# Sedenion product with three products for two outputs, signs turned in the weights, and the x projection ahead of the gather in state 6

**Trace summary.** How to read it: one execution, slowest core, us unless ns; L and a number is a source line. 1 busy time by engine, 2 the same in 40 slices (tenths; PEclk the granted TensorE clock), 3 DMA queues, 4 the chain that set the end, 5 groups by cost and what they waited for, 6 DMA issues and landing times. The chain is left out here.

```text
span 725.4 us, 10579 instructions; the slowest of 8 cores (721.3 to 725.4 us)
## 1 busy us (share of the span) xinstructions
PE 636.0 (88%) x3759; PEld 511.9 (71%) x3759; DVE 522.7 (72%) x834; ACT 388.6 (54%) x759; POOL 411.9 (57%) x281
## 2 busy tenths in 40 slices
PE   8998698779788978896677679699999999999998
PEld 4674475557556745664455556498999999999997
DVE  6798999899989989998999995684334243333334
ACT  2766667776777669667766654453403133123143
POOL 3199899789988997998899873662000000000000
PEclk9999899899899989998965779989999999999999
DMA  8256656366555646465667610400000000000000
GB/s 178 52 122 113 103 102 116 70 88 95 110 84 83 107 89 100 78 109 96 144 146 139 118 25 1 99 1 1 1 13 13 1 13 2 13 13 1 14 3 23
DMA packets 38692, 48.65 MB, mean 67 GB/s; under 512 B 7152, under 2 KB 37872, under 8 KB 38384
## 3 DMA queue, kind: packets, MB, share of 16 engines
q1 hardware_dynamic: 35520, 44.36, 33.5%
q10 hardware_dynamic: 3120, 3.62, 1.6%
HBM read 45.90 MB, written 2.06 MB: 66 GB/s over the span
## 5 line engine op out<-in xcount | busy, mean ns | idle before, releaser
L909 POOL TENSOR_TENSOR drive<-du,brow 128x1152 f32<-128x1152 f32 x95 | 250.9, 2643 | 9.4 <-DMA brow<-rows_dram 9.4
L1010 DVE TENSOR_TENSOR_SCAN hst<-far,carry,drive 128x384 f32<-128x384 f32 x160 | 154.9, 1001 | 2.3 <-ACT far L717 2.2
L717 ACT ACTIVATE far<-delta,aneg 128x384 f32<-128x384 f32 x192 | 110.8, 583 | 61.0 <-DVE hst L1010 56.8
L500 PE MATMUL gather<-ident,prod 128*128 128x128 f32 x864 | 125.5, 297 | 19.5 <-ACT gather L717 19.3
L500 PEld LDWEIGHTS gather<-ident,prod 128*128 128x128 f32 x864 | 112.4, 154 | 29.3 <-issue 22.0
L1407 PE MATMUL wps<-xm,weights 128*128 128x144 f32 x768 | 128.7, 291 | 0.8 <-POOL tpm L1335 0.8
L1311 POOL TENSOR_SCALAR trs<-tmv 96x3 f32<-96x3 f32 x16 | 4.5, 284 | 206.0 <-DVE tmv L1621 205.4
L884 POOL TENSOR_TENSOR prod<-hst,crow 128x384 f32<-128x384 f32 x96 | 97.5, 1016 | 39.9 <-DVE hst L1010 22.0
L1407 PEld LDWEIGHTS wps<-xm,weights 128*128 128x128 f32 x768 | 107.8, 192 | 3.3 <-issue 1.4
L495 PE MATMUL cps<-low,pick_r 128*128 128x384 f32 x96 | 52.7, 549 | 48.8 <-DVE prod L1000 48.8
L1000 DVE TENSOR_TENSOR prod<-hst,cps 128x768 f32<-128x768 f32 x96 | 89.1, 928 | 4.5 <-issue 2.9
(11 more groups left out here) (224 smaller groups left out, 1164.9 us busy)
## 6 DMA issues: line engine op xcount, KB each, us to landing
brow<-rows_dram SPq DMA_DIRECT2D x96, 192.0 KB, 4.2
crow<-crows_dram SPq DMA_DIRECT2D x96, 192.0 KB, 4.2
out_dram<-x_a SPq DMA_DIRECT2D x8, 144.0 KB, 1.7
weights<-wmm_dram ACTq DMA_DIRECT2D x1, 1024.0 KB, 7.7
weights<-wkt_dram ACTq DMA_DIRECT2D x1, 1024.0 KB, 7.9
x_a<-x_dram SPq DMA_DIRECT2D x1, 936.0 KB, 8.5
out_dram<-x_b SPq DMA_DIRECT2D x8, 72.0 KB, 2.0
weights<-wmt_dram ACTq DMA_DIRECT2D x1, 512.0 KB, 6.7
```

Of the source, the lines that this page charges most:

```text
L500: return nc.tensor.matmul(gather_flat[:, bass.ts(b, P)], src[:, b % ND, bass.ts(b // ND, P)], ident[:], is_transpose=True, start=(s == 0 a ...
L717: nc.scalar.activation(decay[m], delta[:, par, m, :], ACT.Exp, scale=aneg[:, m, s:s + 1]).then_inc(decayed.sem, 1)
L909: nc.gpsimd.tensor_tensor(drive[:, t % RING], du[:], brow[:, t % RING, :].unsqueeze(1).broadcast_to([P, ND, TC]), ALU.mult).then_inc(drive ...
L1010: nc.vector.tensor_tensor_scan(hst[:, s % RING, m, :], decay[m], drive[:, s % RING, m, :], carry[:, s, m:m + 1] if n.off else 0.0, ALU.mul ...
```

**Old kernel.**

| | us |
|---|---|
| time, median of 3 runs (725.78 to 727.38) | 727.02 |
| the profiled execution's own time | 727.2 |
| its span, slowest core | 725.4 |
| TensorE busy in the span | 636.0 (88%) |
| VectorE busy | 522.7 (72%) |
| GpSimd busy | 411.9 (57%) |
| ScalarE busy | 388.6 (54%) |
| TensorE busy in 100 to 400 us (layer 0) | 245.6 of 300 |
| VectorE busy in 100 to 400 us | 281.8 of 300 |
| GpSimd busy in 100 to 400 us | 269.7 of 300 |
| TensorE busy in 500 to 700 us (layer 1, steps) | 199.9 of 200 |
| L1407, products of the windows, share of the chain that ended last | 20% |

**Computes.**

```python
def layer0(x):                       # per image, L = 48 * 48 tokens, 384 inner channels, 16 states
    xin, z = split(einsum(x_hwc, in_proj_w))
    u = silu(depthwise_conv3x3(xin))
    dt_low, B, C = split(u @ x_proj_w.T)
    delta = softplus(dt_low @ dt_proj_w.T + dt_proj_b)
    h_t = exp(delta_t * A) * h_(t-1) + (delta_t * u_t) * B_t     # for each of 16 states
    y = sum over states(h_t * C_t) + u * D
    out = out_proj(layernorm(y) * silu(z));  fused = fuse(out)
    return x + instance_norm(fused)

def layer1(x):
    xw = windows(layer_norm(x))      # 16 positions of a window = 16 components i
    # SED_TABLE[i, j, k] is 0, 1 or -1, and not 0 only for j = i ^ k
    y[k] = sum over i of sign[i][k] * xw[i] @ w_sed[i ^ k]       # 16 outputs k, w_sed 16 x 192 x 192
    x = x + gelu(y) @ proj_w + proj_b
    return x + fc2(gelu(fc1(layer_norm(x))))
```

**Patch.** In layer 1, for outputs 2g and 2g + 1 with g of 1 to 7, the two products each that the pair (x[2p], x[2p+1]) takes with two 128 x 128 weights become three: one of a sum or difference of the inputs that both outputs share, and one for each output with a sum or difference of the weights. GpSimd forms the sums of weights (`wsum`) and of inputs (`xsum`) during the head. ScalarE makes sign-turned copies of two weight arrays (`wkm`, `wtm`) before the head, in place of sign-turned inputs (`tpm`) that GpSimd made for each group. The accumulated parts are combined by two copies on ScalarE and three additions on VectorE in each step. VectorE cuts the MLP weights after its subtractions for the first window. In layer 0 the x projection stands ahead of the gather in state 6; one table load of ScalarE, GpSimd's first diagonal weights and two more warm-up products change at the start.

```diff
                         spread_c(n, s, par)
+                    if A and s == 6:
+                        x_proj(n)
                     if O and s < 2:
...
                         z_in(n, 0)
-                    if A and s == 6:
-                        x_proj(n)
                     if X and s == 7:
...
             pe.wait_ge(zeroed, 1)
-            warm_up(3, hst[:, 0, 0])
+            warm_up(5, hst[:, 0, 0])
             steps(pe, emit)
...
                 nc.scalar.activation(u[:, m, :], pre[:, m, :], ACT.Silu).then_inc(u_first, 1)
-                if m == FIRST_ORDER[-1]:
-                    act.wait_ge(u_first, ND)
-                    nc.scalar.preload_act_table_set("natural_log_exp_and_others")
...
                     x_low(n, 1 - par)
+                    if early:
+                        nc.scalar.preload_act_table_set("natural_log_exp_and_others")
                 if X and s == 8:
...
+            pool.wait_ge(diag_set, 2)
             whole_taps(2)
...
         xm = sb("xm", [P, NK, WT])
-        tpp, tpm = sb("tpp", [P, NK // 2, WT]), sb("tpm", [P, NK // 2, WT])
-        neg, ypre, ym = sb("neg", [P, 3, WT]), sb("ypre", [P, 3, WT]), sb("ym", [P, 3, WT])
+        tpp = sb("tpp", [P, NK // 2, WT])
+        wkm, wtm = sb("wkm", [P, NK, P]), sb("wtm", [P, NK // 2, TT, HALF])
+        neg, ypre, ym = sb("neg", [P, 4, WT]), sb("ypre", [P, 3, WT]), sb("ym", [P, 3, WT])
+        wsum, xsum, shared_part = sb("wsum", [P, 2, NK // 2, P]), sb("xsum", [P, 2, NK // 2, WT]), sb("shared_part", [P, WT])
         x2_a, x2_b = sb("x2_a", [P, 2, GT]), sb("x2_b", [HALF, 2, GT])
...
         xm_set, tpp_set = count("xm_set", "H", gs), count("tpp_set", "H", [f"{g}{h}" for g in gs for h in "01"])
-        tpm_set = count("tpm_set", "H", gs)
+        turned_over = sem("turned_over")
...
-        wtile = [f"{g}.{t}" for g in gs for t in range(3)]
+        wtile = [f"{g}.{t}" for g in gs for t in ((0, 1, 2) if g == "0" else (0, 2))]
         wdone, neg_set, ypre_set = of_windows("wdone", wtile), of_windows("neg_set", wtile), of_windows("ypre_set", wtile)
         ym_set = of_windows("ym_set", gs)
+        wsum_set, xsum_set = sem("wsum_set"), sem("xsum_set")
+        part_set, rest_set = (count(name, "E", gs[1:]) for name in ("part_set", "rest_set"))
         x2_set, xa_set, xs_set = count("x2_set", "E", ab(gs)), count("xa_set", "E", ab(gs)), count("xs_set", "E", ab(gs))
...
-            def turn_sign(g):
-                pool.wait_ge(tpp_set.sem, tpp_set.after(head, f"{g}1"))
-                nc.gpsimd.tensor_scalar(tpm[:, g], tpp[:, g], sgn[:, 1:2], 1.0, ALU.mult, ALU.mult).then_inc(tpm_set.sem, 1)
+            def weight_sums(part):
+                some = bass.ts(part // 2, NK // 8)
+                one, two = (wmm.rearrange("p (q e) c -> p q e c", e=2)[:, some, e] for e in (1, 0))
+                nc.gpsimd.tensor_tensor(wsum[:, part % 2, some], one, two, (ALU.add, ALU.subtract)[part % 2]).then_inc(wsum_set, 1)
+            def input_sums(half):
+                pool.wait_ge(xm_set.sem, xm_set.after(head, f"{(half + 1) * NG // 2 - 1}"))
+                some = bass.ts(half, NG // 2)
+                one, two = (xm[:].rearrange("p (q e) w -> p q e w", e=2)[:, some, e] for e in (0, 1))
+                for i, op in enumerate((ALU.add, ALU.subtract)):
+                    nc.gpsimd.tensor_tensor(xsum[:, i, some], one, two, op).then_inc(xsum_set, 1)
...
                     finish_layer0(2), finish_layer0(3)
-                if given(group_at(t, NORM)):
-                    turn_sign(group_at(t, NORM))
+                if 2 <= t < 10:
+                    weight_sums(t - 2)
+                if t == 7:
+                    input_sums(0)
+            input_sums(1)
             for m in range(NG):
...
                     if t < 2:
-                        w = wkt[:, j, :]
+                        w = (wkt if a * b > 0 else wkm)[:, j, :]
                     else:
                         v = tails.index((a * sign[2 * p][k1], b * sign[2 * p + 1][k1]))
-                        w = wtt[:, j // 2, 2 * v:2 * v + 2, :].rearrange("p b c -> p (b c)")
-                    yield p, a < 0, w, (tpp if a * b > 0 else tpm)[:, p, :]
+                        w = (wtt if a * b > 0 else wtm)[:, j // 2, 2 * v:2 * v + 2, :].rearrange("p b c -> p (b c)")
+                    yield p, a < 0, w, tpp[:, p, :]
...
                         last = nc.tensor.matmul(wps[:, t, bass.ts(int(minus), WT)], w, x, start=(e == 0), stop=(e == len(todo) - 1))
+                if pairs[-1] in some:
+                    last.then_inc(wdone.sem, 1)
+            def main_terms(g):
+                plus = {"shared": (0, 0), "y": (1, 1), "v": (1, 2)}
+                less = {"shared": (0, 1), "y": (0, 2), "v": (1, 0)}
+                k = 2 * g
+                for p in pairs:
+                    j = (2 * p) ^ k
+                    r, q = sign[2 * p][k], sign[2 * p + 1][k]
+                    t, u = sign[2 * p][k + 1], sign[2 * p + 1][k + 1]
+                    yield p, (plus if r > 0 else less)["shared"], wmm[:, j, :], xsum[:, int(r * u < 0), p, :]
+                    yield p, (plus if q > 0 else less)["y"], wsum[:, int(q * u > 0), j // 2, :], xm[:, 2 * p + 1, :]
+                    yield p, (plus if t > 0 else less)["v"], wsum[:, int(t * r > 0), j // 2, :], xm[:, 2 * p, :]
+                    for what, h in (("y", 0), ("v", 1)):
+                        a, b = sign[2 * p][k + h], sign[2 * p + 1][k + h]
+                        yield p, (plus if a > 0 else less)[what], (wkt if a * b > 0 else wkm)[:, (2 * p) ^ (k + h), :], tpp[:, p, :]
+            def mains(g, some=pairs):
+                if 0 in some:
+                    if g == 1:
+                        pe.wait_ge(wsum_set, 8)
+                        pe.wait_ge(xsum_set, 2)
+                    for t in (0, 1) if g == 1 else (0,):
+                        pe.wait_ge(ypre_set.sem, ypre_set.after(step_of_windows(g - 1), f"{g - 1}.{t}"))
+                elif g == 1:
+                    pe.wait_ge(xsum_set, 4)
+                todo = list(main_terms(g))
+                banks = [at[0] for _, at, _, _ in todo]
+                for e, (p, (b, third), w, x) in enumerate(todo):
+                    if p in some:
+                        last = nc.tensor.matmul(wps[:, b, bass.ts(third, WT)], w, x, start=(b not in banks[:e]), stop=(b not in banks[e + 1:]))
                 if pairs[-1] in some:
...
                 if given(p):
-                    pe.wait_ge(tpm_set.sem, tpm_set.after(head, f"{p}"))
+                    pe.wait_ge(tpp_set.sem, tpp_set.after(head, f"{p}1"))
+                    if p == 0:
+                        pe.wait_ge(turned_over, 2)
                     for tile in range(3):
...
                 if m == 0:
-                    window(g, 0)
+                    mains(g, pairs[:4])
                     proj(m)
-                    window(g, 1, pairs[:2])
+                    mains(g, pairs[4:5])
                     turn_sums(m)
-                    window(g, 1, pairs[2:])
+                    mains(g, pairs[5:])
                 else:
                     proj(m)
-                    window(g, 0)
+                    mains(g, pairs[:4])
                     turn_sums(m)
-                    window(g, 1)
+                    mains(g, pairs[4:])
                 back(f"M{m}")
...
                 act.wait_ge(wdone.sem, wdone.after(step_of_windows(g), f"{g}.{t}"))
-                if t == 0 and g:
-                    act.wait_ge(ypre_set.sem, ypre_set.after(step_of_windows(g - 1), f"{g - 1}.2"))
-                nc.scalar.activation(neg[:, t, :], wps[:, t, WT:2 * WT], ACT.Copy).then_inc(neg_set.sem, 1)
+                nc.scalar.activation(neg[:, 3 if g else t, :], wps[:, t, WT:2 * WT], ACT.Copy).then_inc(neg_set.sem, 1)
+            def negative_mains(g):
+                act.wait_ge(wdone.sem, wdone.after(step_of_windows(g), f"{g}.0"))
+                act.wait_ge(ypre_set.sem, ypre_set.after(step_of_windows(g - 1), f"{g - 1}.2"))
+                nc.scalar.activation(neg[:, 0:2, :].rearrange("p a w -> p (a w)"), wps[:, 0, WT:3 * WT], ACT.Copy)
+                nc.scalar.activation(neg[:, 2, :], wps[:, 1, 0:WT], ACT.Copy).then_inc(neg_set.sem, 1)
...
+            for dst, src in ((wkm, wkt), (wtm, wtt)):
+                nc.scalar.activation(dst[:], src, ACT.Copy, scale=sgn[:, 1:2]).then_inc(turned_over, 1)
             act.wait_ge(fnb.sem, fnb.after(head, "x"))
...
                 g = m + 1 if m + 1 < NG else None
-                if given(g):
-                    negative(g, 0)
                 take_turn(f"M{m}")
                 if given(g):
-                    negative(g, 1)
+                    negative_mains(g)
...
                 dve.wait_ge(neg_set.sem, neg_set.after(step_of_windows(g), f"{g}.{t}"))
-                if t == 0 and g:
-                    dve.wait_ge(ym_set.sem, ym_set.after(step_of_windows(g - 1), f"{g - 1}"))
```

(18 more changed lines are left out.)

**Effect.** The edit saved 2.8% of the run time.

| | before | after |
|---|---|---|
| time, median | 727.02 us (725.78 to 727.38, 3 runs) | 706.05 us (705.42 to 707.07, 4 runs) |
| the profiled execution's own time | 727.2 us | 705.42 us |
| its span, slowest core | 725.4 us | 703.6 us |
| TensorE busy | 636.0 us (88%) | 620.2 us (88%) |
| VectorE busy | 522.7 us | 528.9 us |

The ratio is 0.9717, with a 95% interval of 0.9697 to 0.9737: the kernel is faster, by 21 us. Now and then a run of any of these kernels shows a lower granted clock on the cores of one die and takes longer (743.9 us for the kernel before); all medians here leave such runs out.

What follows compares the result with a forecast made beforehand. TensorE, never idle and at full clock, was taken to bound the last third. Savings of 14.2 - 0.8 + 0.7 + 7.5 = 21.6 us gave a forecast of 705.5 us, range 700 to 713 us.

Steps and rivals of the forecast that it cites:

- Products saved: Layer 1's steps: 48 products become 40 in seven windows, 56 x 0.253 us = 14.2 us off the end.
- The give-back: Layer 1's steps: shorter stretch between turning sums and turning them back, 20 products instead of 24; 0.8 us lost, most in first window.
- Head of layer 1: Where layer 1 begins: ScalarE's copies at most 0.5 us late, GpSimd's sign turns off the chain; net 0.7 us gained.
- Layer 0, 7.5 us gained: x projection, 3.84 us between two gathers, fits nearly whole into TensorE's 3.46 us gap; 1.5 us in each of five chunks.
- The start, worth nothing: Start of the kernel: the table load and the start were claimed to be worth nothing either way.
- The way to a slower kernel: State 6 input late, projection delays gather, 19 us; shorter stretch leaves 10 us of saving: 736 us; chance of slower 0.02.

**Why the prediction was right.**

The kernel went from 727.02 to 706.05 us; the forecast was 705.5 us. The main cause is the 56 products less in layer 1's steps, where TensorE never idles: with layer 1 alone put back the kernel took 719.19 us, 13.1 us more. The second is the x projection's move in layer 0: with that alone undone it took 713.24 us, 7.2 us more. The move works by filling an idle gap of TensorE, behind which the granted clock had been 0.50; that was not the mechanism forecast.

**Products saved, 14.2 us less 0.8 us given back: held, slightly too large.** The prediction took 56 products at 0.253 us. A step's period fell from 29.29 to 27.32 us, which is eight products of 0.246 us, so seven steps are worth 13.8 us. The give-back was put on the shorter stretch between turning the sums and turning them back, most of it in the first step. That is where it lies, by the trace. The chain of waits after, first step:

```profile
498.66 1.42 PE wps L1462 x10
500.08 0.34 PE fill L1383 x3
500.45 0.32 ACT xt L1568
...
501.19 0.89 DVE tst L1679 x3
...
502.77 0.87 POOL trs L1319
...
503.96 0.67 DVE xt L1689 x2
504.68 0.71 PE fill L1392 x6
```

Here the norm, on ScalarE, VectorE and GpSimd, and not TensorE, carries the chain from 500.4 to 504.7 us. From the first product of that step to the next projection, by their starts in the timeline, it takes 27.73 us (491.43 to 519.16 us), and 29.30 us with the old layer 1 (491.34 to 520.64 us): 1.6 us gained instead of 1.97 us. The later steps lost nothing. So both parts were too large, 14.2 us for 13.8 us and 0.8 us for 0.4 us, and the two errors cancel.

**Head of layer 1, 0.7 us gained: it was zero.** It took 57.7 us from layer 0's last table load to the first Gelu's before and after. ScalarE's two sign-turned copies of the weights were priced at 4.1 us against an idle time of 4.20 us, and were to come at most 0.5 us late. They took 2.00 and 1.99 us and started at 447.49 us, when 0.87 us of the idle time had already passed; the next step starts at 451.29 us, 4.67 us after the idle time began:

```profile
447.49 2.00 ACT L1600 ACTIVATE wkm<-weights,sgn 128x2048 f32<-128x2048 f32 x1 [0.87 <-PEq L124]
449.39 1.99 ACT L1600 ACTIVATE wtm<-weights,sgn 128x2048 f32<-128x2048 f32 x1
```

The normalising step behind them came 7.7 us earlier than before (449.7 against 457.4 us, medians) where layer 0 had ended 8.2 us earlier, so they cost 0.5 us. The rest of the head made that good and no more. The missing sign turns on GpSimd had little to give: TensorE had waited for them only 0.8 us in all before. That they are what made the 0.5 us good is likely, but not shown by a run. By the Trainium skill, "ScalarE: Activation LUTs", "What ACT_TABLE_LOAD costs", an instruction with one pointer operand takes about 280 ns and 0.833 ns a column, 1.99 us for 2048 columns; the trace's 2.00 and 1.99 us agree.

**Layer 0, 7.5 us gained: the size held (7.0 us from the first drive to the last gather's table load, 7.2 us by the run with the move undone), the mechanism was half of it.** The prediction said that the projection's 3.84 us stood between two gathers and that the move hides them in TensorE's idle 3.46 us. It took the 3.84 us as what the projection costs. That is its cost at a granted clock of 0.50, and the clock was there because of that same gap. With the projection left behind the gather, and the gap filled with the same six products once more, the projection took 2.15 us, VectorE's wait of 2.2 us was gone and the kernel took 705.04 us instead of 713.24 us. So filling the gap is the mechanism, by way of the clock; getting the projection out from between the gathers was not needed. With both copies ahead of the gather the clock stayed full too and the kernel took 706.76 us, as the gather came late. That the size held is partly luck: the 2.2 us a chunk were cut to 1.5 us because GpSimd is 90% busy, without a sum. Of the 11.0 us that VectorE had waited for gathers 1.6 us were left, and 7.0 us came off the time; what took the rest was not traced. How much the new place would be worth at the low clock, with the gap left open, was not tried. By the Trainium skill, "TensorE: Matmul & The Clock Gate", "What's actually happening", the array's clock is halved by default and recent activity releases it; that agrees with the granted clock of 0.50 behind the idle gap and 1.00 where one copy of the projection stood on each side of the gather.

**The start, worth nothing: it was 1.15 us.** This term was missed. With three warm-up products instead of five in the changed kernel the first drive (GpSimd's first product for the scans) came 1.3 us later and the median was 707.46 us, which alone is within the noise. Before, TensorE had idled for 2.25 us until its inputs were there, and on five of the eight cores at least one of its first two pairs of records of 480 columns took 1.80 to 1.94 us instead of 0.97 us.

**Sum.** Of 21.6 us forecast 21.0 us were measured. The start (1.15 us too little) and the head (0.7 us too much) went opposite ways, and the steps came to 13.1 to 13.4 us where 13.4 us had been counted. That the total is off by only 0.6 us owes something to these errors cancelling. The way to a slower kernel, a late input to the projection, did not come about: the projection started as soon as the spreading of C ahead of it was through.

**What to carry to other kernels.**

Read a TensorE duration together with the granted clock of its stretch before pricing a move: an operation that takes 3.8 us behind a gap may take 2.15 us once anything fills the gap, and then it need not be moved. Work that has its inputs early belongs into the idle time ahead of a wait, but only as much as ends before that wait is over. Where TensorE is the only busy engine, leaving out products pays their full price, until the path of the norm beside it becomes as long as what is left.

**What the runs showed of the hardware that was not expected.**

- Six products that were thrown away, put into an idle stretch of 3.5 us in each of five chunks, made the kernel 8.2 us faster (713.24 to 705.04 us).
- The clock can fall without one long gap, and stay down while TensorE works. On the slowest core of the changed kernel TensorE was busy for 2.39 us of 124 to 127 us and for 1.17 us of 127 to 130 us, with no idle time over 1.4 us (1.38 us ahead of the gather at 127.77 us, 1.34 us behind it). The granted clock was 0.92 from 127 to 130 us and 0.50 from 130 to 136 us, although TensorE was busy for 2.72 and 3.00 us in those last two stretches. On two other cores it stayed at 1.00 in the same stretches.
- Gathers and input projections scaled with it: a gather took 1.14 us at full and 2.13 us at half clock, a pair of records of 480 columns 0.97 and 1.81 us on TensorE.
